# A new order for the last two tiles of a perceiver layer among its first expert blocks

## The edit

Lists of all five engines in the weave are put in a new order. The weighing of a block moves from VectorE to ScalarE. The ranks no longer wait for the gates: the gates are turned on TensorE in a separate step (turn_gates) that signals on its own. The turned hidden rows get two buffers. The table takes fewer dependent operations (base without the addition of `done`, which close_table now adds to region_no; the block's first row in one operation; no separate conversion of the counts), and its closing part is split off as close_table(s). In the steady loop TensorE turns the rows of the next block in front of the down product, and it begins with block 7. The diff is cut to the engines' lists and the new functions; GpSimd's list stands first after SyncE's.

```diff
--- before.py
+++ after.py
@@ SyncE @@
@@ -480,14 +481,14 @@
             load_bias(3)
             store_xn2(TA, last_xn2_stored)
             load_bias(4)
-            store_y0(TA, last_y0_stored)
-
+
+            sp.wait_ge(table_ready, 3)
+            load_bias(5)
             sp.wait_ge(last_slots_stored, 16 * TOPK)
-            sp.wait_ge(table_ready, 3)
             load_ids(5)
             load_ids(6)
-            load_bias(5)
             store_xn2(TA + 1, last_xn2_stored)
+            store_y0(TA, last_y0_stored)
             load_bias(6)
 
             sp.wait_ge(last_slots_stored, 16 * TOPK * 2)
@@ GpSimd @@
             gather(2)
+            close_slots(T - 1, slots_stored)
             spread_batch(T - 1, BT - 1)
             close_att(T)
-            close_slots(T - 1, slots_stored)
             attend_rstd(T)
+            attend_queries(T, 1)
             close_rms(T)
             pool.wait_ge(xn2_stored, 16 * TA)
             gather(3)
+            close_rstd(T)
             gather(4)
-            close_rstd(T)
+            close_att(T + 1)
             pool.wait_ge(y0_stored, 16 * (TA - 1))
             add(0)
-            attend_queries(T, 1)
+            close_slots(T, last_slots_stored)
             add(1)
-            close_att(T + 1)
-            close_slots(T, last_slots_stored)
             close_rms(T + 1)
-            add(2)
             close_rstd(T + 1)
             pool.wait_ge(last_xn2_stored, 16)
             gather(5)
             gather(6)
+            add(2)
+            close_slots(T + 1, last_slots_stored)
             pool.wait_ge(y0_stored, 16 * TA)
             add(3)
             add(4)
-            close_slots(T + 1, last_slots_stored)
 
             pool.wait_ge(last_xn2_stored, 32)
             gather(7)
@@ -918,7 +919,7 @@
                 if n >= 1:
@@ TensorE @@
-                    ins = mm(bank[4][:, 0:D], hT[:, f, :], arena[:, bass.ds(w + 2 * DC * F + f * D, D)],
+                    ins = mm(bank[4][:, 0:D], hT[n % 2][:, f, :], arena[:, bass.ds(w + 2 * DC * F + f * D, D)],
...
                 pe.wait_ge(chosen_ready, t - 1)
-                pe.wait_ge(gates_ready, t - 1)
                 if not first(t, 2):
                     pe.wait_ge(slots_ready, t - 2)
                 mm(aside[:, 0:E], before[:, :], chosen[:, :], start=True, stop=False)
-                mm(aside[:, 0:E], ones_sq[:, :], chosen_sum[:, :], start=False, stop=True)
-                nc.tensor.transpose(aside[0:E, P:2 * P], gates[:, :], ident[:, :]).then_inc(rank_ps, 1)
+                mm(aside[:, 0:E], ones_sq[:, :], chosen_sum[:, :], start=False, stop=True
+                   ).then_inc(rank_ps, 1)
+
+            def turn_gates(t):
+
+                pe.wait_ge(gates_ready, t - 1)
+                pe.wait_ge(pos_ready, t - 1)
+                nc.tensor.transpose(place(t)[0:E, P:2 * P], gates[:, :], ident[:, :]).then_inc(gT_ps, 1)
...
             turn(T - 1, BT - 1, 0)
+            turn_gates(T - 1)
             pe.wait_ge(table_ready, 1)
             w = block_weights(0)
+            turn(T - 1, BT - 1, 1)
             pe.wait_ge(experts_in, 48 * (E - LATE))
             pe.wait_ge(late_in[0], 16)
             block_gate(0, w)
             close_seed(T - 1)
-            turn(T - 1, BT - 1, 1)
-            pe.wait_ge(late_in[1], 16)
-            pe.wait_ge(y0_ready, TA)
-            block_up(0, w)
             weigh(T - 1, BT - 1)
             attend_spread(T)
             pe.wait_ge(pT1_evac, B)
             block_rows(1)
-            w_last, w = w, block_weights(1)
-            block_turn(0)
-            block_gate(1, w)
+            w_next = block_weights(1)
+            pe.wait_ge(late_in[1], 16)
+            pe.wait_ge(y0_ready, TA)
+            block_up(0, w)
+            attend_project(T)
+            block_gate(1, w_next)
             pe.wait_ge(slots_ready, TA)
             pe.wait_ge(o_evac, B)
             count_choices()
+            close_weigh(T)
+            block_up(1, w_next)
+            turn_rows(misc, xn1, xn1_ready, T, x1T_ps)
+            close_project(T)
+            block_turn(0)
+            attend_half(misc, sq, qk1_ps)
+            pe.wait_ge(count_taken, 2)
+            attend_half(bank[6], sk, k1_ps)
             block_rows(2)
-            attend_project(T)
-            close_weigh(T)
-            block_up(1, w)
-            close_project(T)
+            attend_v(T)
+            w_last, w = w, w_next
+            w_next = block_weights(2)
+            block_gate(2, w_next)
+            attend_scores(T)
+            block_up(2, w_next)
+            block_turn(1)
             pe.wait_ge(late_in[2], 16)
             block_down(0, w_last)
-            w_last, w = w, block_weights(2)
-            block_gate(2, w)
-            turn_rows(misc, xn1, xn1_ready, T, x1T_ps)
-            block_up(2, w)
-            attend_half(misc, sq, qk1_ps)
-            block_turn(1)
-            pe.wait_ge(count_taken, 2)
-            attend_half(bank[6], sk, k1_ps)
             turn_rows(place(T), xn2, xn2_ready, T - 1, x2T_ps)
-            attend_v(T)
             block_rows(3)
             close_route(T)
+            w_last, w = w, w_next
+            w_next = block_weights(3)
+            block_turn(2)
             block_down(1, w_last)
-            attend_scores(T)
-            w_last, w = w, block_weights(3)
+            block_gate(3, w_next)
+            close_rank(T)
+            block_up(3, w_next)
+            turn_gates(T)
             block_rows(4)
-            block_gate(3, w)
-            block_turn(2)
-            block_up(3, w)
-            close_rank(T)
-            block_down(2, w_last)
-            close_seed(T)
-            w_last, w = w, block_weights(4)
-            block_gate(4, w)
             pe.wait_ge(slots_ready, T - 1)
             count_choices()
-            block_up(4, w)
             close_weigh(T + 1)
+            w_last, w = w, w_next
+            block_down(2, w_last)
             close_project(T + 1)
+            close_seed(T)
+            w_next = block_weights(4)
+            block_gate(4, w_next)
             block_turn(3)
-            block_down(3, w_last)
+            block_up(4, w_next)
+            block_down(3, w)
             turn_rows(place(T + 1), xn2, xn2_ready, T, x2T_ps)
+            w_last, w = w, w_next
+            block_turn(4)
+            close_route(T + 1)
+            block_down(4, w)
+            close_rank(T + 1)
             block_rows(5)
-            close_route(T + 1)
-            block_turn(4)
-            block_down(4, w)
-            w = block_weights(5)
-            close_rank(T + 1)
-            block_gate(5, w)
+            w_next = block_weights(5)
+            block_gate(5, w_next)
+            turn_gates(T + 1)
             pe.wait_ge(slots_ready, T)
             count_choices()
-            block_up(5, w)
+            block_up(5, w_next)
             close_seed(T + 1)
-            w_last, w = w, block_weights(6)
             block_rows(6)
+            w_last, w = w_next, block_weights(6)
             block_turn(5)
-
-            for n in range(6, NB):
+            block_gate(6, w)
+            block_up(6, w)
+            block_down(5, w_last)
+            block_turn(6)
+            block_down(6, w)
+            block_rows(7)
+            w = block_weights(7)
+
+            for n in range(7, NB):
                 block_gate(n, w)
                 block_up(n, w)
-                block_down(n - 1, w_last)
+                if n + 1 < NB:
+                    block_rows(n + 1)
+                if n > 7:
+                    block_down(n - 1, w_last)
                 if n + 1 < NB:
                     w_last, w = w, block_weights(n + 1)
-                    block_rows(n + 1)
                 block_turn(n)
             block_down(NB - 1, w)
@@ ScalarE @@
-                a.copy(hT, bank[3][:, :].rearrange("p (f k) -> p f k", f=FT)).then_inc(hT_evac, 1)
+                a.copy(hT[n % 2], bank[3][:, :].rearrange("p (f k) -> p f k", f=FT)).then_inc(hT_evac, 1)
+
+            def block_weigh(n):
+
+                act.wait_ge(ids_in[n % 3], 16 * (n // 3 + 1))
+                if n >= 2:
+                    act.wait_ge(rows_added, 16 * (n - 1))
+                act.wait_ge(down_ps, n + 1)
+                a.activation(y_rows[n % 2], bank[4][:, 0:D], ACT.Copy, scale=ids[:, n, 1:2]).then_inc(y_ready, 1)
 
...
             block_silu(0)
             block_rows(1)
-            block_turned(0)
             close_o1(T, bank[2])
             block_silu(1)
+            attend_x1T(T)
+            block_turned(0)
+            attend_half(0, qk1_ps, qk1_evac)
+            attend_half(1, k1_ps, k1_evac)
             block_rows(2)
-            attend_x1T(T)
-            attend_half(0, qk1_ps, qk1_evac)
-            block_turned(1)
-            attend_half(1, k1_ps, k1_evac)
-            close_x2T(T, bank[2])
             attend_v(T)
             block_silu(2)
+            block_turned(1)
+            attend_exp(T)
+            block_weigh(0)
```

(157 more changed lines are left out.)

## What the kernel has to compute

```python
# x: 32 x 32 x 256, context: 32 x 257 x 256, all f32
x = x + xattn(layernorm(x), context, mask)       # 16 heads of 16, keys and values from the context
x = x + diff_attn(layernorm(x))                  # 8 pairs of heads, att[0] - diff_weight * att[1]
x = x + ffn(layernorm(x))
# ffn: 8 experts, the best 2 of each token
probs = softmax(xf @ router_w.T); keep the top 2, scaled to sum 1
h = silu(xf @ gate_w[e] + gate_b[e]) * (xf @ up_w[e] + up_b[e])      # 256 -> 512
y = sum over e of probs[e] * (h @ down_w[e] + down_b[e])
```

## Where the time went without the edit

| what | value |
|---|---|
| median of three runs | 498.56 us (498.16 to 499.74) |
| profiled execution, its own time | 499.91 us |
| its span in the profile | 498.2 us, mean granted TensorE clock 0.973 |
| busy: TensorE, VectorE, ScalarE, GpSimd | 462.7, 295.2, 204.1, 187.1 us |
| TensorE waits for hidden rows (VectorE L1545), 300 to 400 us | 7.6 us, 3 times, longest 3.3 |
| TensorE waits for the gather of a block, 300 to 400 us | 2.0 us, once |
| TensorE waits for half of the spread queries (VectorE L1769) | 1.2 us, once |
| TensorE busy from 460 to 480 us | 19.57 of 20 us, granted clock 1.00 |

### Profiler output for the unedited kernel

How to read it: one execution, slowest core, us unless ns; L and a number is a source line. 1 busy time by engine, 2 the same in 40 slices (tenths; PEclk the granted TensorE clock), 3 DMA queues, 4 the chain that set the end, 5 groups by cost and what they waited for, 6 DMA issues and landing times.

```text
span 498.2 us, 11412 instructions
## 1 busy us (share of the span) xinstructions
PE 462.7 (93%) x3598; PEld 319.8 (64%) x3598; DVE 295.2 (59%) x1045; ACT 204.1 (41%) x569; POOL 187.1 (38%) x292
## 2 busy tenths in 40 slices
PE   8999999999999999999999999898777999999991
PEld 7777676786786686686686676475454555555551
DVE  4644445668667667667668777869745444444440
ACT  1266546555555544545555554334131222222220
POOL 5221053154154154253253245363532344444422
PEclk9999999999999999999999999899778999999997
DMA  7604505014314203313311115132332554555531
GB/s 246 221 24 147 196 23 168 24 34 140 61 32 127 73 32 115 85 32 110 90 32 32 45 52 161 53 86 54 64 92 68 128 132 123 131 127 126 137 63 21
DMA packets 37265, 46.15 MB, mean 93 GB/s; under 512 B 7928, under 2 KB 29440, under 8 KB 37232
## 3 DMA queue, kind: packets, MB, share of 16 engines
q1 hardware_dynamic: 31968, 39.55, 25.0%
q0 software_dynamic: 4928, 6.05, 7.5%
q10 hardware_dynamic: 336, 0.14, 0.1%
HBM read 39.78 MB, written 6.03 MB: 92 GB/s over the span
## 4 chain that ended last, share of the span: by engine, by line
PE 72%; DVE 9%; issue 8%; POOL 4%; DMA 4%; ACT 1%; POOLq 1%; SPq 0%; DVEq 0%
PE bank L736 10%; PE bank L750 9%; PE bank L893 9%; PE bank L921 7%; PE bank L902 7%; PE bank L822 6%; PE bank L837 4%; PE bank L1005 2%; PE bank L855 2%; PE bank L912 2%; PE bank L788 1%; PE bank L944 1%; PE bank L995 1%; PE bank L1033 1%; PE bank L1021 1%
## 5 line engine op out<-in xcount | busy, mean ns | idle before, releaser
L1435 DVE CUSTOM_DVE_ANT_0 work<-bank,mask_add 128x257 f32<-128x257 f32 x128 | 49.9, 424 | 65.3 <-PE bank L822 64.7
L1279 ACT ACTIVATE work<-work,s_min 128x257 f32<-128x257 f32 x128 | 64.1, 502 | 38.1 <-DVE s_min L1435 37.9
L736 PE MATMUL bank<-arena,wk 128*128 128x256 f32 x256 | 65.6, 400 | 0.5 <-DMA arena<-in_ctxT 0.5
L750 PE MATMUL bank<-wv,arena 128*128 128x256 f32 x256 | 61.2, 382 | 0.0
L587 POOL DMA_INDIRECT out<-work,ids x23 | 36.8, 1600 | 56.2 <-DVE work L1553 48.6
L736 PEld LDWEIGHTS bank<-arena,wk 128*128 128x128 f32 x256 | 47.1, 194 | 11.1 <-issue 4.0
L750 PEld LDWEIGHTS bank<-wv,arena 128*128 128x128 f32 x256 | 49.4, 193 | 6.9
L893 PE MATMUL bank<-arena,zeros 128*128 x92 | 48.1, 648 | 2.0 <-issue 0.2
L921 PE MATMUL bank<-arena,work 128*128 x184 | 47.5, 404 | 2.3 <-ACT work L1210 2.3
L921 PEld LDWEIGHTS bank<-arena,work 128*128 128x128 f32 x184 | 36.6, 202 | 15.6 <-issue 11.3
L566 POOL TENSOR_TENSOR spread<-same_query,p_inv 128x128 f32<-128x128 f32 x32 | 12.8, 401 | 84.3 <-DVE p_inv L1444 84.2
(11 more groups left out here) (227 smaller groups left out, 807.5 us busy)
## 6 DMA issues: line engine op xcount, KB each, us to landing
qT<-expert_bias SPq DMA_DIRECT2D x23, 512.0 KB, 3.7
arena<-in_ctxT SPq DMA_DIRECT2D x32, 256.0 KB, 2.8
arena<-in_gate_w SPq DMA_DIRECT2D x8, 512.0 KB, 3.9
arena<-in_up_w SPq DMA_DIRECT2D x8, 512.0 KB, 5.2
arena<-in_down_w SPq DMA_DIRECT2D x8, 512.0 KB, 8.2
x_all<-in_x SPq DMA_DIRECT2D x4, 256.0 KB, 5.2
expert_x<-xn SPq DMA_DIRECT2D x8, 128.0 KB, 1.8
out<-y SPq DMA_DIRECT2D x8, 128.0 KB, 1.7
```

The lines of the kernel that those rows point to most:

```text
L736: ins = mm(bank[0][:, oc * KM:(oc + 1) * KM], wk[:, c, oc * P:(oc + 1) * P], ctx_b[j][:, c, :], start=(c == 0), stop=(c == DC - 1))
L750: ins = mm(bank[1][:, kt * D:(kt + 1) * D], ctx_b[j][:, c, kt * P:(kt + 1) * P], wv[:, c, :], start=(c == 0), stop=(c == DC - 1))
L1279: a.activation(p_exp[i][:, g, :], s_m[g][:, :], ACT.Exp, bias=s_min[:, g:g + 1], scale=-1.0, accum_out=p_sum[i][:, g:g + 1]).then_inc(exp_ ...
L1435: w.tensor_tensor_reduce(out=s_m[g][:, :], in0=bank[2 + g % 2][:, 0:K], in1=mask_add[:, :], scale=1.0, scalar=BIG, op0=ALU.add, op1=ALU.mi ...
```

## Measured

The kernel now needs 1.6% less time.

| | before | after |
|---|---|---|
| median | 499.15 us (4 runs, 498.16 to 500.15) | 491.09 us (4 runs, 489.08 to 491.22) |
| ratio | | 0.9835, 95% interval 0.9806 to 0.9864 |
| span of the profiled execution | 498.2 us | 489.2 us |
| mean granted TensorE clock | 0.973 | 0.980 |

What follows compares the result with a forecast made beforehand. The prediction took the weave to be bound by tile T's chain from logits to slots, then by T + 1's slots to block 7's rows. Its sum was 498.6 - 7 = 491.5 us, with 486.0 to 497.5 in 8 of 10 cases.

Steps and rivals of the forecast that it cites:

- That TensorE sets the pace outside the weave and none of its work changes there: Outside the weave of the last two tiles: TensorE sets the pace at full clock, its work is unchanged.
- That moving the weighing to ScalarE gives nothing in the loop: In the loop: VectorE is freed of 0.48 us a block but isn't the limit, so no gain.
- That the slots of tile T come about 5 us earlier, those of T + 1 by 5 and 2 to 4 more: In the weave: clearing T's 9.4 us chain from logits to slots brings T's slots about 5 us earlier, T + 1's more.
- That from the slots of T + 1 to the rows of block 7 the time stays 14.8 us, so that the gain equals what these slots gain: End of the weave: this chain is left unchanged at 14.8 us, so the end moves no further than T + 1's slots.
- the strongest way to end slower: ScalarE's weighing of block 4 waits for block 2's addition; 3 us per in-order wait and longer low clock give 501 us.
- That idle and slow time of 14 us bound what can be won in the weave: From 350 to 380 us: TensorE's 9.3 us idle and about 5 us of slowing cap the gain at some 14 us.

## Looking back

### Why the prediction was right in its time and wrong in where the time comes from

The prediction was 491.5 us and the kernel takes 491.09 us. (Its sum, 498.6 - 7, gives 491.6.) The sum named one source for all 7 us, the weave of the last two tiles. The main cause is another one: from block 7 on, TensorE turns the next block's rows ahead of the down product and no longer behind it. With this order alone in the old kernel the time was 493.3 us beside 499.4 us for the old kernel; with this order alone put back in the new kernel it was 495.6 us. The new order of the last two tiles among blocks 0 to 5 (the weave) is the smaller part: 3.8 us by the medians.

Point by point:

- **That TensorE sets the pace outside the weave and none of its work changes there.** This step failed. Its products didn't change, but their order did, and the old order held a wait of 0.37 us in each block: the gate product needs the copy of its rows by ScalarE (0.37 us), and that copy had only four transposes to hide behind. Blocks started 6.19 us apart before and 5.82 us after, 4.7 us from block 8 to block 22. The profile of the kernel before showed TensorE busy for 19.57 of 20 us in the loop and put the small gap ahead of the gate's weight load down to "issue"; the prediction took both for a full engine and priced the loop at nothing. The traces of the kernel before could have shown it: started back to back at full clock, its products take 1.72 (gate, as it does in the weave where nothing holds it) + 1.72 (up) + 1.73 (down) + 0.22 (next rows) + 0.44 (hidden rows) = 5.83 us a block, and the blocks started 6.19 us apart.
- **That moving the weighing to ScalarE gives nothing in the loop.** Right: with this alone the kernel took 498.96 us beside 499.40 us, and blocks stayed 6.19 us apart.
- **That the slots of tile T come about 5 us earlier, those of T + 1 by 5 and 2 to 4 more.** The first part was mis-sized: T's came 2.9 us earlier (347.84 to 344.96; their distance from the logits fell from 9.4 to 6.5 us, while the logits stayed at 338.4). What the prediction took as standing in between was partly misread: the softmax, the weighing and the biases do, but no table does: the first operation of the next one is at 350.06, behind the slots. And the new order put 1.1 us of sums for T + 1's attention in between (338.51 to 339.60), and three small operations of VectorE took 1.05, 0.43 and 0.54 us where they had taken 0.23 each, with GpSimd at work beside them (that GpSimd is the cause was not tested). T + 1's slots came 8.6 us earlier (371.39 to 362.79), within the stated 7 to 9, with the split between the tiles mis-sized.
- **That from the slots of T + 1 to the rows of block 7 the time stays 14.8 us, so that the gain equals what these slots gain.** This failed too: it became 19.8 us, and the rows came only 3.6 us earlier. The slots were not what came last any more. The chain that the prediction took as left alone was changed: the last table now stands on VectorE behind block 5's hidden rows (it used to stand ahead of them), and block 5 was held by ScalarE: the weighing of block 4 waited 3.68 us for the addition of block 2, with the copy of block 5's rows behind it. With copy and silu put ahead of that weighing the kernel took 487.9 us beside 491.0 us on the same chip, and the 20.1 us from slots to rows there became 17.7. What the table's new place costs beyond that was not tried. The wait for the addition had been named in the prediction, as the strongest way to end slower, and priced at 3 us. It was there, but it did not make the kernel slower than before: it took back part of the gain.
- **That idle and slow time of 14 us bound what can be won in the weave.** From 350 to 380 us the 9.3 idle us fell to 4.6 and the slowing of about 5 us to 2.5. That is 7 us by these windows, while the gate of block 8 starts only 4.0 us earlier: part of the idle time moved to the stretches beside (TensorE busy 8.53 us from 340 to 350 for 9.92 before, and 7.73 from 380 to 390 for 9.89).

So it was luck that the time was met: two errors of about the same size cancelled, 4.7 us of the loop that were not counted, and about 3 of the 7 us of the weave that were counted and not delivered (the whole of it measured 3.8 us).

The Trainium skill, "TensorE: Matmul & The Clock Gate", section "Architectural detail: the array is 16× 32×32, not 1× 128×128", says that the queues of ScalarE and VectorE are strictly first in, first out. The trace of the kernel after agrees: the copy whose rows were turned by 361.89 started at 364.29, right after the weighing that waited ahead of it. The Trainium skill, "PSUM — Partial Sum Buffer", section "Engine vs sequencer instructions", says that matrix products start and complete in program order. The trace agrees as far as it goes: in the loop before, gate, up and down products start in the order of the program (448.98, 450.80, 452.51), and the gate product is the one that waits for its copy. Whether a later product could have gone first is not shown, as up needs the same copy and down a later one; what hid the copy was the new order in the program.

What stays open: which single move in the weave brought the slots of T + 1 forward was not tried, only the weave as a whole. The new order in the loop also has a price: a block's rows must be gathered sooner by the 1.7 us of the down product, and in one of 14 blocks they were late, which made that block 6.21 us long.

### What to carry to other kernels

Check a loop in which one engine looks full by its period: read the start of the same instruction in two passes, and ask of each operand that another engine copies what work stands between its producer and its user. A share of 98% hid 6% of the period here. The trace shows the turn of the hidden rows as busy until 448.87 (448.27 + 0.60) though such a turn takes 0.44 us where the next product follows at once, so part of the wait counted as busy, and the rest was called issue. Then read the waits of the new order as well: what is used earlier must also arrive earlier. And when a step moves to another engine, read all that it waits for: on its new engine everything behind it in the list waits for it too. A forecast that meets the time should still be checked stretch by stretch.

### What the runs showed of the hardware that was not expected

- The granted clock is not settled by one idle gap. With the copy of block 5's rows and its silu ahead of block 4's weighing in ScalarE's list, the gate of block 5 took 1.98 us in one execution and 3.44 us in another, after the same idle gap of 0.55 us ahead of it; over 360 to 370 us the granted clock was 1.00 and 0.83. TensorE's rows of the stretch before (350 to 360 us) show it busy 9.39 and 9.65 us, at full clock in both. What differed just before the gate is small: TensorE had waited 0.52 us for the gather of these rows in the first and 0.74 us in the second. That this decides is not shown. At the lower level (1.2 of 2.4 GHz) the gate took 3.78 us for 1.88.
- With the old order of the loop put back in the new kernel the runs spread over 6 us (492.47 to 498.68), and its profiled execution, 492.47 us, is the fastest of the ten, 3.1 us below their median. So one profile of the new weave may not be typical, and only the medians carry its share of 3.8 us.
